# VectorE's byte-wise column moves: adding a zero held in PSUM instead of copying

### What does this kernel compute?

```python
h = jnp.maximum(_layernorm(x, axis=-1), 0.0)
x = x + gcn2(h)      # twice: relu(segment_sum((h @ W)[src] * dinv[src] * dinv[dst], dst) + b)
h = jnp.maximum(_layernorm(x, axis=-1), 0.0)
# edge network: relu([h[src], h[dst]] @ W1 + b1) @ W2 + b2, mean over the edges of each target
x = x + agg / jnp.clip(counts, 1.0)[:, None]
```

### Which lines change?

VectorE's 48 moves per group become tensor_tensor additions of the same 64x4 bytes and a float zero of 64x4 that lies in PSUM, in an unused part of a bank of `ps_a`. The zero is written once before conv1. ScalarE's and SyncE's shares are left alone.

```diff
--- before.py
+++ after.py
@@ -192,6 +192,7 @@
         ps_a = ctx.enter_context(nc.psum_tensor("ps_a", [P, 2, 512], F32))
         ps_z = ctx.enter_context(nc.psum_tensor("ps_z", [P, 2, 512], F32))
         ps_iota = ps_a[:, :, W:2 * W]
+        ps_zero = ps_a[D:2 * D, 0, 2 * W:2 * W + 4]
@@ -811,7 +812,8 @@
                 dve.wait_ge(acc_started[p], 2 + CHUNKS)
                 dve.sem_inc(added[p], 2)
-                columns = column_steps(dve, dve.tensor_copy, p, 0, BY_DVE, cols_by_dve)
+                columns = column_steps(dve, lambda out, col: dve.tensor_tensor(out, col, ps_zero, ALU.add),
+                                       p, 0, BY_DVE, cols_by_dve)
@@ -843,6 +845,7 @@
             for k in range(2):
                 link(dve.tensor_copy(ps_iota[:, k, :], iota_w[:, :]))
+            link(dve.memset(ps_zero, 0.0))
             dve.wait_ge(weights_loaded, 16 * 9)
```

### Where does the old version spend its time?

How to read it: one execution, slowest core, us unless ns; L and a number is a source line. 1 busy time by engine, 2 the same in 40 slices (tenths; PEclk the granted TensorE clock), 3 DMA queues, 4 the chain that set the end, 5 groups by cost and what they waited for, 6 DMA issues and landing times.

```text
span 5780.6 us, 123237 instructions
## 1 busy us (share of the span) xinstructions
PE 2952.1 (51%) x15876; PEld 2675.9 (46%) x15877; DVE 3089.4 (53%) x21888; ACT 3010.0 (52%) x26092; POOL 4267.3 (74%) x4416
## 2 busy tenths in 40 slices
PE   4444444444444445444444444495655555555555
PEld 3344333333433344444444444475555555555555
DVE  5566666666666466666666666643333333333333
ACT  3877777777777687777777777621111111111111
POOL 2677777777777677777777777667777777777776
PEclk9855656565566656666656656577777777777777
DMA  2211111111111111111111111143333333333322
GB/s 49 46 28 30 30 29 29 29 30 30 30 29 29 28 28 32 31 31 32 31 31 32 32 31 31 28 126 85 85 85 86 86 85 85 86 86 86 85 86 77
DMA packets 288092, 295.72 MB, mean 51 GB/s; under 512 B 141524, under 2 KB 192866, under 8 KB 286838
## 3 DMA queue, kind: packets, MB, share of 16 engines
q0 software_dynamic: 137568, 192.36, 13.6%
q1 hardware_dynamic: 148492, 95.76, 5.9%
q10 hardware_dynamic: 1168, 0.30, 0.0%
HBM read 263.21 MB, written 24.87 MB: 50 GB/s over the span
## 4 chain that ended last, share of the span: by engine, by line
POOL 50%; issue 25%; SPq 20%; PE 2%; DVE 1%; ACT 1%; DVEq 0%; POOLq 0%; DMA 0%; ACTq 0%
POOL gath L555 50%; SPq L461 15%; SPq L342 4%; SPq L443 1%; PE ps_a L1254 1%; ACT hidden L1060 0%; DVEq L379 0%; PE ps_a L1189 0%; DVE onehot L634 0%; DVE hi_hot L683 0%; PE ps_z L1227 0%; ACT acc L1054 0%; PE ps_z L1189 0%; SPq L484 0%; POOLq L561 0%
## 5 line engine op out<-in xcount | busy, mean ns | idle before, releaser
L555 POOL DMA_INDIRECT gath<-conv_table,idx x2736 | 2722.2, 995 | 880.3 <-issue 829.5
L1060 ACT ACTIVATE hidden<-acc 64x4 uint8 x24960 | 2469.4, 187 | 390.0 <-issue 385.9
L1254 PE MATMUL ps_a<-onehot,gath 128*64 128x128 f32 x5472 | 1250.9, 421 | 1862.8 <-DMA b_win<-conv_table 1151.0
L1254 PEld LDWEIGHTS ps_a<-onehot,gath 128*64 128x64 f32 x5472 | 1109.3, 226 | 1925.9 <-issue 1469.2
L358 DVE COPY hidden<-acc 64x4 uint8 x18720 | 1571.8, 198 | 697.1 <-issue 679.9
L555 POOL DMA_INDIRECT gath<-source_table,idx x1563 | 1515.2, 969 | 508.4 <-issue 475.7
L1153 ACT ACTIVATE hidden<-hidden 128x1024 f32<-128x1024 f32 x196 | 206.6, 1054 | 1690.5 <-DVE hidden L930 1690.5
L1366 PE MATMUL ps_e<-b_win,onehot_t 128*128 128x128 f32 x3126 | 661.2, 397 | 795.8 <-DVE onehot_t L918 795.8
L1366 PEld LDWEIGHTS ps_e<-b_win,onehot_t 128*128 128x128 f32 x3126 | 611.5, 300 | 832.9 <-issue 455.8
L930 DVE TENSOR_TENSOR hidden<-ps_e,gath 128x1024 f32<-128x1024 f32 x196 | 239.4, 1221 | 1261.0 <-DMA gath<-source_table,idx 1241.9
L762 DVE TENSOR_TENSOR onehot<-ps_a,rel_col 128x1024 f32<-128x1024 f32 x588 | 715.6, 1217 | 103.7 <-issue 95.0
(11 more groups left out here) (131 smaller groups left out, 1192.2 us busy)
## 6 DMA issues: line engine op xcount, KB each, us to landing
b_win<-conv_table SPq DMA_DIRECT2D x6240, 0.2 KB
rel_bc<-relative_targets_bf SPq DMA_DIRECT2D x196, 256.0 KB
gath<-conv_table,idx POOLq DMA_INDIRECT x2736, 2.4
gath<-source_table,idx POOLq DMA_INDIRECT x1563, 2.5
b_win<-target_table SPq DMA_DIRECT2D x196, 64.0 KB
source_table<-onehot_t SPq DMA_DIRECT2D x25, 256.0 KB, 2.3
target_table<-hidden SPq DMA_DIRECT2D x25, 256.0 KB, 2.5
conv_table<-t_sb SPq DMA_DIRECT2D x5, 640.0 KB, 7.7
```

What stands on the lines that cost most here:

```text
L555: pool.indirect_dma_start(out=gath[:, s, c, 0:width], out_offset=None, in_=table, in_offset=bass.IndirectOffsetOnAxis(ap=idx[:, s, c:c + 1 ...
L1060: columns = column_steps(act, lambda out, col: act.activation(out, col, ACT.Copy), p, BY_DVE, BY_COLS, cols_by_act)
L1254: last = pe.matmul(ps_a[0:lhs.shape[1], k, 0:W], lhs, onehot[:, k, c, :], start=(c == 0), stop=(c == n - 1))
```

### What were the times without the change?

| | before |
|---|---|
| time, median of 3 | 5782.6 us (5777.73 to 5793.36) |
| the profiled execution | 5782.32 us, span 5780.6 us |
| PE busy | 2952.1 us (51%) |
| DVE busy | 3089.4 us (53%), 21888 instructions |
| ACT busy | 3010.0 us (52%), 26092 instructions |
| POOL busy | 4267.3 us (74%), 4416 instructions |
| chain that ended last | POOL 50%; issue 25%; SPq 20%; PE 2% |

### What happened to the run time?

New time over old: 0.9978, so close to no change.

The kernel with the addition takes 5768.38 us (median of 19 runs, 5760.36 to 5773.04), the kernel before 5780.34 us in the runs beside it (19 runs): a ratio of 0.9978, 95% interval 0.9971 to 0.9985. It is 12 us faster, where 105 us were forecast. The profiled execution took 5773.04 us, its span is 5771.3 us.

What follows compares the result with a forecast made beforehand. GpSimd's gather pace, 9.1 us a group, was taken to bound the convolution passes. 5782.6 us less 150 us for shorter gathers plus 45 us lost to SyncE and ScalarE gave 5678 us, 8 times in 10 between 5615 and 5795 us.

Steps and rivals of the forecast that it cites:

- The gathers get shorter: Convolution passes: with the add leaving gathers alone, the 2736 GpSimd gathers fall from 995 to 940 ns, 150 us off.
- the risk that the long gathers had another cause: Convolution gathers: a smaller risk that VectorE's copies don't cause the long ones and nothing changes; within 0.3% given 0.12.
- The addition costs the kernel nothing on VectorE: VectorE's bursts: 16 adds take 1.6 us against 1.28 us for copies, just filling the 0.3 us wait for addresses.
- The slower outcome that was feared: VectorE: an add every 0.14 us, 48 needing 6.7 us, 1 us beyond slack, ending near 5900 us; slower given 0.18.
- Only GpSimd's pace sets the end: Convolution passes: 2736 gathers with issue make 3.55 ms, 9.1 us a group, the bound unless another engine needs more.
- The 45 us: Whole kernel: a quarter to a third of the 150 us gain counted as lost to SyncE and ScalarE, close behind GpSimd.
- 55 ns x 2736 gathers: Convolution passes: the predicted saving, 2736 x (995 - 940) ns = 150 us, from gathers no longer lengthened by copies.

### Why was the prediction wrong?

The forecast was 5678 us, 105 us faster; the kernel takes 5768 us, 12 us faster than before, ratio 0.9978 (0.9971 to 0.9985). The direction was right, the size was not. The time lies inside the stated range of 5615 to 5795 us only because that range reached past the time of the kernel before.

**Main cause of the outcome.** The change makes GpSimd's gathers shorter, and that saving is hidden behind SyncE. In a convolution pass SyncE issues 16 small row fetches for each group, and its own instruction stream needs 9.03 us a group before and 9.05 us after, nearly as long as the 9.09 us of seven gathers with copies. Taking 51 ns off each gather brought GpSimd to 8.74 us and the kernel to SyncE's 9.04 us. With SyncE's issues cut from 16 to 13, the kernel with the addition took 5648.2 us, ratio to the kernel before 0.9683 (0.9666 to 0.97), while the same cut with the copy left in gave a ratio of 1.0 (0.9991 to 1.001). The addition alone was worth 12 us on one chip; on another, where the kernel before takes 5832 us, the relief of SyncE alone was worth nothing and both together 184 us. The addition alone wasn't measured on that second chip. Against the 5780 us of the first the same 5648 us are 132 us less, an estimate of what both are worth there.

**The gathers get shorter: right.** Forecast were 995 to 940 ns, measured 995 to 944 ns, 137.5 us off GpSimd's busy time where 150 us were named. Before, 583 of the 588 gathers above 1 us overlapped a copy; after, 3 of 2736 are above 1 us. What spares them is the operand in PSUM: with the zero in SBUF instead, the gathers took 1045 ns and the kernel 5914.6 us, 1.4% more than the kernel before beside it. So the risk that the long gathers had another cause, and that therefore nothing changes, didn't come true, though the time hardly moved. The Trainium skill ("SBUF — State Buffer", section "Who interferes with whom") says that a VectorE instruction with at most one SBUF input, outside the two-port modes, doesn't contend with GpSimd. The trace agrees, with 944 ns beside the adds.

**The addition costs the kernel nothing on VectorE: right, but not for the reason given.** Forecast was a burst of 16 adds of 1.6 us, the extra 0.3 us filling the wait for the next addresses. A burst takes 1.34 us instead of 1.28 us, the wait stays at 0.34 us, and the small rest comes out of VectorE's slack: its idle time before the window adds, mostly for TensorE, fell from 449.8 to 379.6 us. The slower outcome that was feared, an add every 0.14 us, was far off, with an add every 0.075 us. Its price of 5900 us doesn't follow from its own terms either: 390 groups at 1 us more, less 150 us, end near 6020 us, and the 4.9 us named for 48 copies include the waits for addresses, while the 6.7 us for 48 adds don't.

**"Only GpSimd's pace sets the end": this step failed.** The prediction held that GpSimd alone set the time of the convolutions as long as no other engine needs more than 9.1 us a group, and it took off only 45 us, a quarter to a third of the 150 us, for SyncE and ScalarE being close behind. What was lost is 125 of the 137.5 us: SyncE needs 9.04 us a group. The claim was read from GpSimd's row, which showed no wait but issue, and from the chain, half of which was GpSimd's. Both were true and neither says how far behind the next engine is. The chain also gave SyncE's queue 20%, over the whole span; over the stretch of the convolutions it was already shared:
```profile
by line: POOL gath L555 34.6%; SPq L461 27.3%; issue 26.6%; SPq L342 6.5%; SPq L443 1.1%; ACT hidden L1060 0.7%; PE ps_a L1254 0.7%; ACT acc L1054 0.4%; SPq L484 0.3%; PE ps_z L1227 0.2%; SPq L457 0.2%; ACT acc L1053 0.2%; POOLq L561 0.1%; 
```
```profile
by line: SPq L462 50.4%; issue 29.0%; SPq L343 12.0%; SPq L444 2.0%; PE ps_a L1257 1.6%; ACT hidden L1063 1.3%; ACT acc L1057 0.4%; SPq L437 0.3%; SPq L485 0.3%; SPq L458 0.3%; ACTq L343 0.2%; SPq L457 0.2%; SPq L459 0.2%; PE ps_z L1230 0.2
```
These are the chains of waits from 500 to 3700 us, first of the kernel before, then of the kernel after. GpSimd's 34.6% beside 27.3% for SyncE's fetches before fit two chains of nearly one length, between which the walk changes; after, the fetches have 50.4% and GpSimd isn't among the lines shown. And inside both convolutions, from 400 to 1800 us and from 2200 to 3550 us, SyncE never waited on a semaphore for more than 0.1 us, before or after: it ran at its own pace. The 45 us were a guess at a number that the trace of the kernel before had: from one of SyncE's loads of column indices to the one eight groups later it takes 72.2 us, 9.03 us a group. The right sum was the drop from the greater pace to the next one, (9.09 - 9.03) us x 390 groups = 23 us at most, and not 55 ns x 2736 gathers. In the two profiled executions the gain is all in the first convolution, whose last window add comes at 1950.4 us before and 1937.4 us after; in the second, SyncE had been as slow as GpSimd all along (9.02 and 9.03 us between window adds).

**What the freed time turned into.** GpSimd's pauses over 0.4 us went from 47.8 to 183.2 us in all, 135 us more: it fills its eight slots and then waits, 65.0 us at the end of the first convolution instead of 15.4, 81.4 us at the end of the second instead of 32.4.

### What carries over to other kernels?

Before counting a saving on the engine that never waits, measure the period of every other engine in the same stretch from its own timeline (start of one round of its loop to the start of the next, queue and address loads included): the gain ends at the second slowest. A queue engine shows no busy time, so a page's busy shares hide it; its instruction stream can be as full as a compute engine's. And where two engines share a pace, test the reliefs together: here the shorter gathers alone brought 12 us and the relief of SyncE alone nothing, each on its own chip, and the two together brought a ratio of 0.968.

### What did the runs show of the hardware?

- Small VectorE operations (bursts of 64x4 bytes) lengthen GpSimd's indirect gathers here when all their operands lie in SBUF, the two-input addition as well as the copy: 1045 ns mean with the zero in SBUF, 989 to 1017 ns with the copy, 944 ns with the zero in PSUM. The Trainium skill ("SBUF — State Buffer", section "Who interferes with whom") says that an operation with two SBUF inputs contends with a GpSimd instruction that reads SBUF; the gathers here behave so, at 64x4 bytes too.
- The gathers of the copying kernel differ between chips and runs (989, 995 and 1017 ns in three of its runs, two of them with SyncE's issues changed; the kernel before takes 5775 us on one chip and 5832 us on another), while those beside the addition with the zero in PSUM are 944 ns in all four runs. How the bursts fall against the gathers is the likely reason, which wasn't tested.
- A fetch of one row whose address lies in a register costs SyncE 0.42 us of its stream, though its DMA instruction takes 0.225 us; the rest is address arithmetic, a move and the gaps between them. A fetch that reused the address of the one before it cost 0.32 us. A turn of SyncE's loop, once in eight groups, costs it some 2.7 us.
